# A block of two routed feed-forward layers around a mixer, on one core: one SP loop over both runs of a pair, warm-ups of other lengths, and the second group's norm and addition dealt out anew between GpSimd, VectorE and ScalarE

## The diff under test

There are four edits.

1. SP's loop now goes once over the 40 tiles of a pair: each turn loads the tile four ahead, whichever run it is in, and then stores the tile two behind.
2. The warm-ups before pair 0 are 12 in place of 18. Before pair 1 there are 14 ahead of `ranks(3)` and 8 behind it, in place of 12 behind it.
3. VectorE collects the last quad of run 1 between its gates: the two picks behind the first and second gate, and the measuring ahead of the fourth.
4. Of the four quads of ("c", 1), GpSimd multiplies and adds quads 0 and 1 only. ScalarE applies the norm to quads 2 and 3, behind `copy_mixed(0, 3)` and ahead of three copies of transposed rows. VectorE no longer applies it to them; it multiplies and adds them, and measures all of ("x", 2) first.

```diff
-        VECTOR_NORMED = [..., (("c", 1), 0), (("c", 1), 2), (("c", 1), 3), (("a", 1), 0), (("x", 2), 0)]
+        VECTOR_NORMED = [..., (("c", 1), 0), (("a", 1), 0), (("x", 2), 0)]
-        SCALAR_NORMED += [(("c", 1), 1)] + [(("a", 1), k) for k in (1, 2, 3)]
+        SCALAR_NORMED += [(("c", 1), k) for k in (1, 2, 3)] + [(("a", 1), k) for k in (1, 2, 3)]
...
-            for r in range(RUNS):
-                g = r % GROUPS
-                if g == 0:
-                    start_run(r)
-                    for i in range(RING):
-                        load_tile(r, i)
-                for i in range(TILES + LAG):
-                    if i + RING < TILES:
-                        load_tile(r, i + RING)
-                    elif i < TILES and g < GROUPS - 1:
-                        if i + RING == TILES:
-                            start_run(r + 1)
-                        load_tile(r + 1, i + RING - TILES)
-                    if i >= LAG:
-                        store_tile(r, i - LAG)
+            PAIR = GROUPS * TILES
+            for first in range(0, RUNS, GROUPS):
+                start_run(first)
+                for i in range(RING):
+                    load_tile(first, i)
+                for m in range(PAIR + LAG):
+                    ahead, done = m + RING, m - LAG
+                    if ahead < PAIR:
+                        if ahead == TILES:
+                            start_run(first + 1)
+                        load_tile(first + ahead // TILES, ahead % TILES)
+                    if done >= 0:
+                        store_tile(first + done // TILES, done % TILES)
...
-            add_second_rows(1, 0, 1, 2, 3)
+            add_second_rows(1, 0, 1)
...
             copy_mixed(0, 3)
-            turn_rows(2, 1)
-            turn_rows(2, 2)
-            turn_rows(2, 3)
+            apply_norm(("c", 1), 2, 3)
+            for k in (1, 2, 3):
+                turn_rows(2, k)
...
-            warm_up(18)
+            warm_up(12)
...
+            wait_bank(pe, ("ranks", 3))
+            warm_up(14, bank(("ranks", 3)))
             ranks(3)
             wait_all_emptied(("logits", 3))
-            warm_up(12)
+            warm_up(8)
...
-            for k in range(3):
-                gate_outputs(0, k)
+            gate_outputs(0, 0)
             collect_pick(1, 3, 0)
+            gate_outputs(0, 1)
+            collect_pick(1, 3, 1)
+            gate_outputs(0, 2)
+            measure(("c", 1), 3)
             gate_outputs(0, 3)
-            collect_pick(1, 3, 1)
-            measure(("c", 1), 3)
             find_norm(("c", 1), LN_EPS_FFN)
             apply_norm(("c", 1), 0)
-            measure(("x", 2), 0, 1)
-            apply_norm(("c", 1), 2)
-            measure(("x", 2), 2, 3)
-            apply_norm(("c", 1), 3)
-            for k in range(QUADS):
-                dve.wait_ge(rows_added, k + 1)
-                measure(("a", 1), k)
+            measure(("x", 2), 0, 1, 2, 3)
+            dve.wait_ge(rows_added, 1)
+            measure(("a", 1), 0)
+            dve.wait_ge(rows_added, 2)
+            scale_rows(("c", 1), 2)
+            add_rows(1, 2)
+            measure(("a", 1), 1, 2)
+            scale_rows(("c", 1), 3)
+            add_rows(1, 3)
+            measure(("a", 1), 3)
```

More of the change, by code:

```diff
@@ L325, in token_rows @@
             return ap[g * TOKENS:(g + 1) * TOKENS, :].rearrange("(p j) d -> p j d", p=P)
-        VECTOR_NORMED = [(("c", 0), 0), (("a", 0), 0), (("a", 0), 1), (("c", 1), 0), (("c", 1), 2), (("c", 1), 3), (("a", 1), 0), (("x", 2), 0)]
+        VECTOR_NORMED = [(("c", 0), 0), (("a", 0), 0), (("a", 0), 1), (("c", 1), 0), (("a", 1), 0), (("x", 2), 0)]
         SCALAR_NORMED = [(("x", 0), k) for k in range(QUADS)] + [(("x", 1), k) for k in range(QUADS)]
         SCALAR_NORMED += [(("c", 0), k) for k in (1, 2, 3)] + [(("a", 0), 2), (("a", 0), 3)]
-        SCALAR_NORMED += [(("c", 1), 1)] + [(("a", 1), k) for k in (1, 2, 3)]
+        SCALAR_NORMED += [(("c", 1), k) for k in (1, 2, 3)] + [(("a", 1), k) for k in (1, 2, 3)]
         SCALAR_NORMED += [(("x", 2), k) for k in (1, 2, 3)] + [(("x", 3), k) for k in range(QUADS)]
```

## The computation

```
def ffn(h):                                  # on layernorm(x)
    logits = h @ Wr.T + br                   # 8 experts
    vals, idx = top_k(logits, 2); w = softmax(vals)
    out = sum over both picks of w * (gelu(h @ W1[e].T + b1[e]) @ W2[e].T + b2[e])
    return layernorm(out + h) * ln_w + ln_b
def mixer(h):
    s = silu(depthwise_conv(h @ w1.T + b1w))     # 3 taps
    y = state_space_scan(s) ; v = silu(h @ v1.T + b1v)
    return (y * v) @ w2.T + b2w
x = x + 0.5 * ffn(layernorm(x))
x = x + mixer(layernorm(x))
x = x + 0.5 * ffn(layernorm(x))
```

## The kernel as it stood

| what | us |
|---|---|
| three timed executions | 491.07, 491.36, 488.83 (median 491.07) |
| the profiled execution, its own time | 489.37 |
| its span, first to last instruction | 486.7 |
| TensorE matmuls busy | 356.4 (73%) |
| VectorE busy | 385.4 (79%) |
| ScalarE busy | 287.1 (59%) |
| GpSimd busy | 294.2 (60%) |

### Its profile

One profiled execution on the slowest core, in us unless ns is written; L12 is line 12 of the kernel. 1 busy time (PEld: TensorE's weight loads), 2 busy tenths in 40 slices (PEclk: granted clock), 3 DMA queues, 4 the chain that ended last, 5 costly groups with the idle time before them and its releaser, 6 DMA issues.

```text
span 486.7 us, 13085 instructions
## 1 busy us (share of the span) xinstructions
PE 356.4 (73%) x4703; PEld 338.9 (70%) x4703; DVE 385.4 (79%) x1087; ACT 287.1 (59%) x387; POOL 294.2 (60%) x299
## 2 busy tenths in 40 slices
PE   8790089999899950699985998499999899920000
PEld 8370088999899950599785998489999899920000
DVE  5998939999988979975798656859876579976876
ACT  4756719888788833342235843758888788805120
POOL 6177778770177757774170577667760477747771
PEclk9565579999999995599977999689999999985555
DMA  8954935565377741211000011155674475522431
GB/s 286 396 150 101 334 99 110 151 146 111 83 159 141 137 106 44 50 48 36 1 1 0 25 55 50 49 115 121 151 150 101 110 142 142 119 80 75 130 74 56
DMA packets 85888, 53.97 MB, mean 111 GB/s; under 512 B 56514, under 2 KB 77250, under 8 KB 85314
## 3 DMA queue, kind: packets, MB, share of 16 engines
q1 hardware_dynamic: 77636, 36.35, 28.1%
q0 software_dynamic: 8192, 16.79, 14.6%
HBM read 16.38 MB, written 26.25 MB: 88 GB/s over the span
## 4 chain that ended last, share of the span: by engine, by line
PE 43%; DVE 26%; issue 10%; POOL 7%; ACT 7%; DMA 5%; DVEq 1%; SPq 0%; ACTq 0%; POOLq 0%
POOL stage L561 6%; PE z_ps L940 4%; PE z_ps L942 4%; PE z_ps L941 4%; PE y_ps L957 4%; PE y_ps L959 4%; PE y_ps L958 4%; DVE st L1186 3%; DVE tile_y L1414 3%; DVE xn L1512 3%; ACT xn L650 2%; DMA slot_y<-tile_y 2%; DVE W L1395 2%; DVE xn L1239 2%; PE z_ps L840 1%
## 5 line engine op out<-in xcount | busy, mean ns | idle before, releaser
L561 POOL DMA_INDIRECT stage<-slot_y,slots x128 | 139.9, 1093 | 89.0 <-issue 88.1
L545 POOL DMA_INDIRECT slot_x<-halves,slots x128 | 136.2, 1064 | 73.0 <-issue 37.2
L705 ACT ACTIVATE hid<-z_ps,scales 128x1024 f32<-128x1024 f32 x80 | 87.2, 1090 | 42.9 <-PE z_ps L942 35.6
L1403 DVE SCALAR_TENSOR_TENSOR split_buf<-hid,scales,split_buf 128x1024 f16<-128x1024 f32 x40 | 51.3, 1283 | 27.9 <-ACT split_buf L709 27.2
L1403 DVE SCALAR_TENSOR_TENSOR turned<-hid,scales,turned 128x1024 f16<-128x1024 f32 (+1 forms) x40 | 49.1, 1229 | 12.9 <-ACT turned L709 8.0
L940 PE MATMUL z_ps<-tile_x,W 128*128 128x128 f16 x320 | 56.0, 220 | 2.5 <-DMA tile_x<-slot_x 2.4
L957 PE MATMUL y_ps<-W,split_buf 128*128 x320 | 55.7, 219 | 2.5 <-DVE split_buf L1403 2.0
L941 PE MATMUL z_ps<-tile_x,W 128*128 128x128 f16 x320 | 55.9, 220 | 0.0
L942 PE MATMUL z_ps<-tile_x,W 128*128 128x128 f16 x320 | 55.8, 220 | 0.0
L959 PE MATMUL y_ps<-W,split_buf 128*128 x320 | 55.7, 219 | 0.0
L958 PE MATMUL y_ps<-W,split_buf 128*128 x320 | 55.7, 219 | 0.0
(11 more groups left out here) (275 smaller groups left out, 1088.5 us busy)
## 6 DMA issues: line engine op xcount, KB each, us to landing
slot_y<-tile_y SPq DMA_DIRECT2D x76, 128.0 KB
slot_x<-tile_y SPq DMA_DIRECT2D x2, 2560.0 KB, 9.6
resid<-in_x SPq DMA_DIRECT2D x8, 256.0 KB, 9.8
stage<-in_W1T SPq DMA_DIRECT2D x1, 2048.0 KB, 14.0
stage<-in_W2T SPq DMA_DIRECT2D x1, 2048.0 KB, 18.2
slot_x<-halves,slots POOLq DMA_INDIRECT x128
stage<-slot_y,slots POOLq DMA_INDIRECT x128, 2.5
vec<-in_vectors SPq DMA_DIRECT2D x1, 1024.0 KB, 10.9
```

Of the source, the lines that this page charges most:

```text
L545: pool.indirect_dma_start(out=slot_x[g], in_=halves[:, g, j, :], in_offset=None, out_offset=bass.IndirectOffsetOnAxis(ap=slots[:, g, k, j: ...
L561: pool.indirect_dma_start(out=stage[:, g, k, j, :], out_offset=None, in_=slot_y[g], in_offset=bass.IndirectOffsetOnAxis(ap=slots[:, g, k, ...
L705: nc.scalar.activation(hid[:, half, :, rows], z_ps[half][:, :, rows], ACT.Gelu, scale=INV1).then_inc(gelu_done, 1)
L1403: nc.vector.scalar_tensor_tensor(hid_lo[tile.slot][:, :, rows], hid[:, half, :, rows], SH, hid_hi[tile.slot][:, :, rows], ALU.mult, ALU.su ...
```

## On the chip

Change in run time: -1.5%.

| | us |
|---|---|
| before, four timed executions | median 489.99 (488.83 to 491.36) |
| changed, four timed executions | median 483.37 (481.14 to 484.50) |
| ratio | 0.9851, 95% interval 0.981 to 0.9893 |
| the changed kernel's profiled execution | 481.14, span 479.0 |

The kernel became 1.5% faster. The ratio is not the quotient of the two medians, which is 0.9865 and lies inside the interval. The forecast was 484.0, the range 480 to 487.5. The kernel before has a fourth execution here, 488.91, so its median is 1.1 us lower than the 491.07 that the prediction started from.

A forecast was written before the change was run, and what follows sets the result against it. TensorE was taken to pace the tile loops, short dependent VectorE and ScalarE steps the mixer between them. Terms summed to -6.1 us: 483.3 from the profiled execution's 489.4, with 484.0 taken as the middle; range 480 to 487.5.

The forecast's parts named there:

- Edit 1, -0.8 and -1.7: SP's loop at both run passages: tile 24 loads sooner, TensorE's waits go; -0.8 us in pair 0, -1.7 in pair 1.
- The fear that the gathers bound the loop: Rival, tile loops: gathers bind once the gaps go, 1 to 2 us back, 485.5; chance 0.19 shared with a late clock.
- Warm-ups before pair 0, +0.2: Start of pair 0: six fewer warm-ups start nothing sooner, clock nearly surely up; +0.2 us, bounds -0.1 and +1.7.
- Edit 3 brings nothing by itself: End of mixer 0: norm of ("c", 1) begins some 1.9 us earlier, but what follows waits for ScalarE; no gain alone.
- its role as what makes edit 4 possible: End of mixer 0: collecting between gates makes the norm ready early enough for edit 4; no size of its own.
- Edit 4, -1.5: Group 1's rows, end of mixer 0: last measuring of ("a", 1) ends at 253.4, not 254.9; -1.5 us, bounds 0 and -3.0.
- for the scatter it brings little: Mixer 1: a raised clock helps run 2's scatter little, as VectorE's routing stands before it; left out of the sum.
- the one that I had named as a bound: Mixer 1: TensorE's idle time goes, so the clock may be up; another 1.5 us, giving edit 4's bound of -3.0.
- Warm-ups before pair 1, -2.3: Start of run 2: tile 0 starts on landing, 2.0 us sooner, plus 0.3 for slow products; -2.3 us, bounds -1.2 and -2.5.
- The sum: Whole kernel: -0.8 - 1.7 + 0.2 - 1.5 - 2.3 = -6.1 us, forecast 484.0 us.
- The chances: Outcome: 482 to 486 us 0.58, 479.5 to 482 0.14, 485 to 488.5 0.19, within 0.5% 0.05, slower 0.04.

The follow-up runs named there:

- the one with 16: The interleaved kernel with 16 warm-ups in place of 12 before pair 0; 481.18 us, ratio 0.9834 to the kernel before.
- after_again: The changed kernel, unaltered, measured and profiled once more; 481.89 us, ratio 0.9836 to the kernel before.
- Kept busy: Changed kernel plus five GpSimd multiplications of a quad behind its second quad, results unread; 486.44 us, ratio 0.9941 to the kernel before.
- the interleaved kernel: Changed kernel with ScalarE's norms of quads 1 to 3 between its copies, VectorE's (a, 1) work in its waits; 480.83 us, ratio 0.9832 to the kernel before.

## Afterwards

### Why the prediction was right, step by step

- **Edit 1, -0.8 and -1.7: right.** The two profiles gave -0.8 and -1.9, the means over all of them -1.0 (tile 0's first result to mixer 0's scan, 149.8 without the edit and 148.8 with it) and -1.7 (R, the one exception left out), and edit 1 alone 2.9 us (0.0059 x 489.3; 1.5 to 4.2) against 2.5. R is 107.1 to 107.2 in seven of the eight executions with it, and 108.2 to 110.1 in the six without it. The fear that the gathers bound the loop came true once.
- **Warm-ups before pair 0, +0.2: right on the mean, wrong in its reason.** I reasoned that the clock would rise within the shorter batch, that the tile is next by almost nothing, and that the fill hides the rest. The clock did rise. But TensorE then stood idle till the tile landed: 1.33 and 1.80 us in the two executions in which the clock stayed up, and 1.92, 2.03, 2.90 and 2.91 in the four in which it fell back at the tile's start or within its first products. F was then 5.75 to 6.46 and not 5.28, so +0.5 to +1.2 us (+0.5 as the mean of all six). No execution with 18 (idle 0.79 us at most) shows the fall. That the idle time is the cause is an inference from these twelve and the one with 16; 1.80 and 1.92 lie too near each other for a limit. The other side was left out as well: in some executions the 18 held the tile up. From load to first result the mean is 9.0 with 18 and 9.1 with 12, so the term is +0.1.
- **Edit 3 brings nothing by itself: the step failed, at small cost.** The norm did begin 2.0 us sooner (234.85 with pair 0's 0.8, before 237.62). The step said that what follows waits for ScalarE; the trace of edit 3 alone has its last measuring 0.6 us sooner. And its role as what makes edit 4 possible was a mistake: edit 4 alone gives the same 1.5 us.
- **Edit 4, -1.5: right for the measuring, too small for the scatter.** It was to end at 253.4, and with pair 0's 0.8 at 252.6; it ended at 252.61. M is 1.48 us shorter in every kernel that has edit 4 and nothing else new in that stage. The rest of mixer 1 I had left out of the sum ("for the scatter it brings little"): -0.6. The source was the one that I had named as a bound. The warm-ups end later, TensorE no longer stands idle 5.05 us, and the clock in mixer 1 rises sooner: before, it was 0.50 to 0.52 from 260 to 266 us; in the changed kernel it was 1.00 from 258 on, and the first eight transposes took 1.04 us and not 1.97. These eight don't decide it, though. In after_again and in edit 4 alone they still took 1.91 and 1.92 us, the clock was up from about 262, and S was 15.9 all the same:

```profile
260.44 1.91 PE L838 MATMUL z_ps<-ident,xn 128*128 128x128 f32 x8
```

  In all of these ranks(2) is ready when VectorE asks. The term is -2.1. Kept busy, GpSimd brought the wait back (0.86 us) together with the idle time: the same link seen from the other side.
- **Warm-ups before pair 1, -2.3: right for the pair of profiles, too large as a mean.** L fell by 2.5 us between the two profiles. But before's 10.4 is the long end of the six kernels with the old batches (9.0 to 10.4, mean 9.7); the seven with the new ones have 7.9 to 9.4, mean 8.4. That is -1.3. The edit alone measured -2.0 (0.9 to 3.1), which holds both. The mis-sized step is that I read L from one execution, in which the first tile began 4.60 us behind its load, and at 1.2 GHz; the mean of the six is 4.2, and in only two of them it began at 1.2 GHz. The new tile began 2.5 to 2.9 us behind its load, as forecast, but what lies behind it (5.4 to 5.8 us to the first result before, 5.4 to 6.6 now) didn't shrink: in three of the seven TensorE waits for the third tile. The clock of 1.00 was no sure thing either. Where TensorE waited 0.6, 0.6, 0.7 and 2.24 us between the 14 and ranks(3), the 16 rows behind took 2.02 us; where it waited 2.23, 3.73 and 3.85, the clock had fallen and they took 3.4 to 3.8.
- **The sum.** As means over the profiled executions the terms are -1.0 - 1.7 + 0.1 - 2.1 - 1.3 = -6.0, forecast -6.1, and the medians differ by 6.6 and 7.2 us (7.3 and 8.0 by the ratios, give or take 2.1 and 1.3). That the sum came out so near is partly luck: -2.3 was a microsecond too large, and the 0.6 of the scatter and 0.2 of edit 1 were missing. What the measurement has beyond the terms, 0.6 to 2 us, no stage shows. The four edits alone add up to 9.1 us by their ratios (2.9 + 2.0 + 3.2 + 1.0), each with an interval of 1.1 to 1.4 us to either side, so whether they simply add is neither shown nor refuted. The 12 warm-ups before pair 0 measured 1.0 us faster by themselves (-2.3 to +0.1), and from load to first result the traces show 0.1 the other way; no gain of theirs is shown.
- **The chances** in the prediction's list add up to 0.91 faster and 0.05 same, where its last line has 0.90 and 0.06; nothing hangs on it.

### What to carry to other kernels

Where loads and stores share a queue, order them by when each can start: a load that is free must not stand behind stores that wait for another engine, above all at the seam between two loops. Size a batch of warm-ups from the landing of the first tile backwards. In these traces one that ended 1.9 us or more ahead of it went with a fall of the clock (0.5 to 1.2 us), and one that ended late held the tile by about half a microsecond; against each other that was worth 0.1 us on the mean, so the gain lies less in the number than in a batch that isn't plainly too long, as before pair 1. Before costing a start from a profile, look at the same stage in several executions: a stage of short dependent steps repeats to hundredths, one that waits for a DMA's landing doesn't.

### What the hardware showed

- The granted clock can fall with the first tile's own products in flight: in the interleaved kernel, after 1.92 us without work, tile 0's products were 0.056 us apart at 69.6 us and 0.107 from 69.7 on.
- GpSimd's elementwise operations lengthened VectorE's with two SBUF inputs by 0.75 us each on average (2.99 / 4), and VectorE's four short norms from 1.11 to 3.61 us, but not its measurings.
- SP's transposing load of 128x2x256 takes 1.19 to 1.3 us of the queue where nothing holds it (2.11 at 370.03); where TensorE stood waiting for the first load of a pair, its first product came 2.5 to 3.8 us after the issue.
